# PE's order inside an attention half from a written table, single-tile value products, all projections before the first half

**Trace summary.** The page is one execution under the profiler, slowest core; times in us unless marked ns, Lnnn a source line. Parts: engine busy times, 40 slices in busy tenths (PEclk is TensorE's granted clock), DMA queues, the critical chain, the costliest instruction groups (busy, mean ns, idle before and its releaser), DMA issues. The chain is left out here.

```text
span 4689.2 us, 80714 instructions
## 1 busy us (share of the span) xinstructions
PE 4043.5 (86%) x32618; PEld 1705.8 (36%) x32618; DVE 3338.0 (71%) x5510; ACT 2769.3 (59%) x2997; POOL 156.5 (3%) x230
## 2 busy tenths in 40 slices
PE   5888888999998988887888888989888878888889
PEld 3322225545563322224332224633222233322236
DVE  5888884432047899995788886178999967888870
ACT  2777773211114788884577775147888855777751
POOL 1000000000000000000000000010000000000000
PEclk8999999999998999999999999989999998999999
DMA  2000000001000000000000001000000000000000
GB/s 60 10 14 14 15 14 21 17 16 37 0 7 19 12 17 17 16 13 15 14 13 16 14 15 34 7 15 17 17 14 14 17 11 15 14 15 14 14 25 18
DMA packets 87643, 78.37 MB, mean 17 GB/s; under 512 B 42514, under 2 KB 75747, under 8 KB 87272
## 3 DMA queue, kind: packets, MB, share of 16 engines
q1 hardware_dynamic: 87272, 73.21, 6.6%
HBM read 27.29 MB, written 2.10 MB: 6 GB/s over the span
## 5 line engine op out<-in xcount | busy, mean ns | idle before, releaser
L863 DVE TENSOR_REDUCE L2sat_mx<-L2sat_ring 128x2 f32<-128x1024 f32 (+1 forms) x672 | 621.9, 965 | 65.4 <-PE L2sat_ring L639 54.5
L863 DVE TENSOR_REDUCE L3sat_mx<-L3sat_ring 128x2 f32<-128x1024 f32 (+1 forms) x672 | 621.9, 965 | 65.4 <-PE L3sat_ring L639 54.5
L769 ACT ACTIVATE L3sat_p<-L3sat_s,L3sat_alpha 128x1024 f32<-128x1024 f32 x512 | 543.5, 1113 | 116.7 <-PE L3sat_s L661 114.8
L769 ACT ACTIVATE L2sat_p<-L2sat_s,L2sat_alpha 128x1024 f32<-128x1024 f32 x512 | 543.5, 1113 | 116.7 <-PE L2sat_s L661 114.8
L863 DVE TENSOR_REDUCE L0at_mx<-L0at_ring 128x2 f32<-128x802 f32 (+1 forms) x672 | 508.4, 789 | 103.1 <-PE L0at_ring L639 101.6
L863 DVE TENSOR_REDUCE L2cat_mx<-L2cat_ring 128x2 f32<-128x802 f32 (+1 forms) x672 | 508.0, 789 | 98.9 <-PE L2cat_ring L639 97.6
L863 DVE TENSOR_REDUCE L3cat_mx<-L3cat_ring 128x2 f32<-128x802 f32 (+1 forms) x672 | 508.1, 789 | 98.1 <-PE L3cat_ring L639 96.8
L769 ACT ACTIVATE L3cat_p<-L3cat_s,L3cat_alpha 128x1024 f32<-128x1024 f32 (+1 forms) x416 | 447.4, 1112 | 154.1 <-PE L3cat_s L661 154.1
L769 ACT ACTIVATE L2cat_p<-L2cat_s,L2cat_alpha 128x1024 f32<-128x1024 f32 (+1 forms) x416 | 447.3, 1112 | 153.9 <-PE L2cat_s L661 153.8
L769 ACT ACTIVATE L0at_p<-L0at_s,L0at_alpha 128x1024 f32<-128x1024 f32 (+1 forms) x416 | 447.3, 1112 | 153.5 <-PE L0at_s L661 153.3
L639 PE MATMUL L3sat_ring<-L3sat_k,L3sat_q 49*128 49x512 f16 x1024 | 258.6, 391 | 85.6 <-DVE L3sat_mx L863 74.2
(11 more groups left out here) (519 smaller groups left out, 5014.3 us busy)
## 6 DMA issues: line engine op xcount, KB each, us to landing
L2sat_k<-L2s_part SPq DMA_DIRECT2D x96, 64.0 KB, 2.4
L3sat_k<-L3s_part SPq DMA_DIRECT2D x96, 64.0 KB, 2.3
L0at_k<-L_part SPq DMA_DIRECT2D x96, 50.0 KB, 2.2
L2cat_k<-L2c_part SPq DMA_DIRECT2D x96, 50.0 KB, 2.2
L3cat_k<-L3c_part SPq DMA_DIRECT2D x96, 50.0 KB, 2.2
L_w<-in_L_xcond_e_w SPq DMA_DIRECT2D x3, 1536.0 KB, 11.2
L0at_q<-L_part SPq DMA_DIRECT2D x192, 16.0 KB, 1.8
L2sat_q<-L2s_part SPq DMA_DIRECT2D x192, 16.0 KB, 1.8
```

Of the source, the lines that this page charges most:

```text
L769: nc.scalar.activation(b.p[0:rows, pair % 2, kt % 2, :, :], b.s[0:rows, unit % 2, :, :], ACT.Exp, scale=b.alpha[0:rows, 2:3]).then_inc(s.p ...
L863: nc.vector.tensor_reduce(b.mx[:, gr.job % 2, gr.at:gr.at + gr.count], b.ring[:, gr.bank:gr.bank + gr.count, 0:WIDE], AX.X, ALU.max).then_ ...
```

**Starting point.**

| | before |
|---|---|
| median of 3 runs | 4695.54 us |
| profiled execution, its span | 4690.98 us, 4689.2 us |
| granted TensorE clock, mean of the span | 0.959 |
| PE busy | 4043.5 us (86%) |
| DVE busy | 3338.0 us (71%) |
| ACT busy | 2769.3 us (59%) |
| POOL busy | 156.5 us (3%) |

**Computes.**

```python
qkv = x_norm @ W_qkv + b_qkv                      # 16 heads of 16
attn_w = jax.nn.softmax(jnp.einsum('bhqd,bhkd->bhqk', q, k) * scale, axis=-1)
attn_out = jnp.einsum('bhqk,bhkd->bhqd', attn_w, v)
```

**Change tried.** PE's order within a half is written out as a string, one for 13 and one for 16 key tiles: S is one tile's scores of the second pass, V one tile's value product, A two chunks in banks 0 and 1, B one chunk in bank 2, M the transpose of the next half's maxima, O that of the last half's output. Value products are made for one key tile instead of two, one tile (13) or two tiles (16) behind; `p` becomes four buffers of one tile, instead of two of a pair. All sixteen blocks are projected in the lead, spread by cost among its chunks; GpSimd splits ten of them there, and no late projection is left. ACT issues half of the first head's loads from its own queue, after its first six evacuations.

```diff
+TURNS = {13: "ASBVASBVASSBVAOVASSBVABSAVBVASSBVASBVASMVASBVSAVV",
+         16: "SBVASVBSASBVASBVSAVSBAVSVABSVSAVSBVAVVMASSOVAVBSSAVBVAS"}
+BEHIND = {13: 1, 16: 2}
...
+    scored, weighed, normed = 0, -BEHIND[NT], 0
     for j in range(JOBS):
...
+        for turn in TURNS[NT]:
+            if turn == "S":
+                order.append(("score", *divmod(scored, NT)))
+                scored += 1
+            elif turn == "V":
+                if weighed >= 0:
+                    order.append(("weigh", *divmod(weighed, NT)))
+                weighed += 1
+            elif turn == "M":
+                if j + 1 < JOBS:
+                    group("max", j + 1, 0, 1, 2)
+            elif turn == "O":
+                if j:
+                    group("out", j - 1, 0, 1, 2)
+            elif count["chunk"] < total:
+                chunks(0 if turn == "A" else 2)
...
-                ("p", [P, 2, 2, 2, BANK], F32), ("late", [P, 2, BANK], F32), ("mx", [P, 2, CHUNKS], F32), ("nm", [P, 2, CH], F32),
+                ("p", [P, PB, 2, BANK], F32), ("mx", [P, 2, CHUNKS], F32), ("nm", [P, 2, CH], F32),
...
+        def load_first(eng, o):
+            eng.wait_ge(s.q_rows, 2)
+            eng.wait_ge(s.k_rows, 4)
+            eng.wait_ge(s.hi_early, HALF // 2)
+            eng.wait_ge(s.lo_early, HALF // 2)
+            load_keys(eng, 0, o)
+            eng.wait_ge(s.hi_early, EARLY)
+            eng.wait_ge(s.lo_early, EARLY)
+            load_queries(eng, 0, 0, o)
...
-            def weigh(j, pr):
-                h, last = j // 2, min(2 * pr + 2, NT)
-                pe.wait_ge(s.probs, j * NT + last)
-                if pr == 0:
+            def weigh(j, kt):
+                h, rows = j // 2, tiles[kt][1]
+                pe.wait_ge(s.probs, j * NT + kt + 1)
+                if kt == 0:
...
+            def exponential(j, kt):
+                unit, rows = j * NT + kt, tiles[kt][1]
+                act.wait_ge(s.scores, 2 * (unit + 1))
+                if unit >= PB:
+                    act.wait_ge(s.pv, unit - PB + 1)
+                nc.scalar.activation(b.p[0:rows, unit % PB, :, :], b.s[0:rows, unit % 2, :, :],
+                                     ACT.Exp, scale=b.alpha[0:rows, 2:3]).then_inc(s.probs, 1)
...
+            for at in range(EARLY):
+                evacuate(at)
+            load_first(act, TILE2)
+            if n % P:
+                act.wait_ge(s.v_set, 1)
+            for at in range(EARLY, len(pieces)):
+                evacuate(at)
             act.wait_ge(s.lo_early, EARLY)
-            act.wait_ge(s.lo, HALF - EARLY)
...
+            act.wait_ge(s.lo, 2 * HALF - EARLY)
+            for what, i, kt in order:
+                if what == "score":
+                    exponential(i, kt)
+                elif what == "weigh" and kt == NT - 1:
+                    copy_acc(i)
```

More of the change, by code:

```diff
@@ L349, in _ @@
                 mm.then_inc(s.turned, 1)
-Group = namedtuple("Group", "kind job at count bank order incs after after_act")
-def plan(NT, JOBS, CHUNKS, late, first_piece, leading):
-    AHEAD = 16
[L361 to L372, removed]
-        else:
[L374 to L419, removed]
-    for j in range(JOBS):
[L421 to L443, removed]
@@ new lines, with plan, group, chunks @@
+Group = namedtuple("Group", "kind job at count bank order incs after")
+TURNS = {13: "ASBVASBVASSBVAOVASSBVABSAVBVASSBVASBVASMVASBVSAVV",
+         16: "SBVASVBSASBVASBVSAVSBAVSVABSVSAVSBVAVVMASSOVAVBSSAVBVAS"}
+BEHIND = {13: 1, 16: 2}
+def plan(NT, JOBS, CHUNKS, pieces):
+    AHEAD = 16
+    total = JOBS * CHUNKS
+    groups, order = [], []
+    count = {"order": 0, "incs": 0, "chunk": 0}
+    held = {0: None, 2: None}
+    def group(kind, job, at, n, bank):
+        count["incs"] += n
+        order.append(("group", len(groups), 0))
+        groups.append(Group(kind, job, at, n, bank, count["order"], count["incs"], held[bank]))
+        held[bank] = count["order"]
+        count["order"] += 1
+    def chunks(bank):
+        job, at = divmod(count["chunk"], CHUNKS)
+        n = min(1 if bank else 2, CHUNKS - at)
+        group("chunk", job, at, n, bank)
+        count["chunk"] += n
+    owed, of_all, done = 0.0, sum(cost for _, cost in pieces) / (CHUNKS + AHEAD), 0
+    left, bank, maxed = list(pieces), 0, None
+    while count["chunk"] < CHUNKS + AHEAD:
+        if maxed is None and count["chunk"] >= CHUNKS + 6 and bank:
+            group("max", 0, 0, 1, 2)
+            maxed = 0
+        else:
+            chunks(bank)
+        bank = 2 - bank
+        while left and of_all * count["chunk"] >= owed + left[0][1]:
+            owed += left[0][1]
+            order.append(("piece", left.pop(0)[0], 0))
+    order += [("piece", at, 0) for at, _ in left]
+    scored, weighed, normed = 0, -BEHIND[NT], 0
+    for j in range(JOBS):
+        for turn in TURNS[NT]:
[14 more added lines that the diff above has]
+                chunks(0 if turn == "A" else 2)
+    order += [("weigh", *divmod(i, NT)) for i in range(weighed, JOBS * NT)]
+    group("out", JOBS - 1, 0, 1, 2)
+    return groups, order
@@ L451, in attention @@
     NT = len(tiles)
-    PAIRS = -(-NT // 2)
     JOBS = 2 * NH
@@ L466, in attention @@
     EARLY = HALF - 2
[L467 to L471, removed]
+    pieces = ([("block", i) for i in range(EARLY + 4)] + [("value", t) for t in range(NT)]
+              + [("block", i) for i in range(EARLY + 4, 2 * HALF)])
+    FIRST = EARLY + 4
+    mixed = list(range(FIRST, FIRST + 4)) + [at for pair in zip(range(FIRST + 4, len(pieces) - 6), range(len(pieces) - 6, len(pieces))) for at in pair]
+    mixed += [at for at in range(FIRST, len(pieces)) if at not in mixed]
+    pieces = pieces[:FIRST] + [pieces[at] for at in mixed]
+    PB = 4
+    groups, order = plan(NT, JOBS, CHUNKS, [(at, 2 if pieces[at][0] == "block" else 1) for at in range(FIRST, len(pieces))])
     last_chunk = {gr.job: gr.order for gr in groups if gr.kind == "chunk"}
@@ L487, in attention @@
         LOAD = 6 * 16
-        wabs = b.p[:, 0, :, :, :].rearrange("p a b c -> p (a b c)").rearrange("p (j k d) -> p j k d", j=2 * KC, k=KC)[:, 0:2]
+        wabs = b.p[:, 0, :, :].rearrange("p a b -> p (a b)").rearrange("p (j k d) -> p j k d", j=2, k=KC)
         def full(i):
-            if i >= HALF:
-                return b.late[:, i % 2, 0:blocks[i][3]]
-            return b.p[:, 1 - i // 4 % 2, i % 4 // 2, i % 2, 0:blocks[i][3]]
+            at = (i + 4) % (2 * PB)
+            return b.p[:, at // 2, at % 2, 0:blocks[i][3]]
         def half_of(i, which):
@@ L498, in half_of, with load_keys @@
             return part[:, m, j, which, c0:c0 + cs]
-        def load_keys(sp, h):
+        def load_keys(eng, h, o):
             of = slice(h % 8 * DH, (h % 8 + 1) * DH)
[L502 to L505, removed]
@@ L507, in load_queries @@
-        def load_queries(sp, h, half):
+            eng.dma_start(b.k[o:o + DH, h % 2, 0:n], part[of, h // 8, 0, 0, 0:n]).then_inc(k_in[h % 2], 16)
+            eng.dma_start(b.k[o + DH:o + 2 * DH, h % 2, 0:n], part[of, h // 8, 0, 0, 0:n]).then_inc(k_in[h % 2], 16)
+            eng.dma_start(b.k[o + LOWROWS:o + MROWS, h % 2, 0:n], part[of, h // 8, 0, 1, 0:n]).then_inc(k_in[h % 2], 16)
+        def load_queries(eng, h, half, o):
             of = slice(h % 8 * DH, (h % 8 + 1) * DH)
             to = slice(half * BANK, (half + 1) * BANK)
[L510 to L513, removed]
+            c0 = half * QROWS + (BANK if o else 0)
+            eng.dma_start(b.q[o:o + DH, h % 2, to], part[of, h // 8, 1, 0, c0:c0 + BANK]).then_inc(q_in[h % 2][half], 16)
+            eng.dma_start(b.q[o + DH:o + 2 * DH, h % 2, to], part[of, h // 8, 1, 1, c0:c0 + BANK]).then_inc(q_in[h % 2][half], 16)
+            eng.dma_start(b.q[o + LOWROWS:o + MROWS, h % 2, to], part[of, h // 8, 1, 0, c0:c0 + BANK]).then_inc(q_in[h % 2][half], 16)
@@ L532, in _ @@
                         sp.dma_start(b.k[o + MASKROW:o + MASKROW + 1, r, 0:n], mask_row).then_inc(s.mask_in, 16)
[L533 to L540, removed]
+            load_first(sp, 0)
+            load_keys(sp, 1, 0)
+            load_keys(sp, 1, TILE2)
             sp.wait_ge(s.hi, HALF - EARLY)
             sp.wait_ge(s.lo, HALF - EARLY)
-            load_queries(sp, 0, 1)
-            load_queries(sp, 1, 1)
+            for h, half in ((0, 1), (1, 0), (1, 1)):
+                load_queries(sp, h, half, 0)
+                load_queries(sp, h, half, TILE2)
             for other in also:
@@ L554, in _ @@
                     sp.wait_ge(s.scores, 2 * NT * 2 * (h - 1))
-                    load_keys(sp, h)
-                    load_queries(sp, h, 0)
-                    load_queries(sp, h, 1)
+                    for o in (0, TILE2):
+                        load_keys(sp, h, o)
+                    for half in range(2):
+                        for o in (0, TILE2):
+                            load_queries(sp, h, half, o)
             sp.wait_ge(s.m_in, 32 * JOBS)
@@ L587, in values @@
                 if h >= 2:
```

(92 more changed lines are left out.)

**Predicted.** It took no single engine as the limit: PE and DVE wait for each other through the three-bank ring. 135 + 20 + 20 - 25 = 150 us less gave 4545 us, 8 in 10 between 4430 and 4680.

**Outcome.** New time over old: 0.9653, so faster.

The changed kernel takes 4528.53 us (median of 4 runs, 4523.7 to 4537.56) against 4693.34 us of the kernel before in the same comparison: ratio 0.9653, 95% interval 0.9633 to 0.9672, 165 us less.

The account below looks back on a forecast made before the run.

Parts of the forecast that it names:

- Idle time to win: In PE's and DVE's waits for each other: 45 us won in each of three 13-tile stages, 135 us.
- The bound: In the five attention stages, at most about 430 us can go, if DVE never waited again for PE's chunks.
- The reason given for it: In the three-bank ring, a pair's value product holds PE 1.00 us while a free bank stays empty; a single 0.57 us.
- The cost of single products: On PE, 0.14 us for each pair undone: 27 us a 13-tile stage, 36 us a 16-tile one, 153 us in all.
- The 16-tile stages: In the two stages with 16 key tiles, PE and DVE both nearly full: 10 us won each, 20 us.
- The late projections: The eight late blocks cost PE about the same in the lead as within the halves.
- The leads: ACT's later evacuations and GpSimd's ten splits lengthen each stage's lead: 5 us a stage, 25 us against the gain.
- the two queues: First loads from two queues halve PE's 8.06 us wait before the first chunk: 4 us in five stages, 20 us.

**Why the prediction came out right, and which of its steps did not.**

The prediction was 4545 us (4430 to 4680), and 4528.5 us were measured. Its sum, 150 us, met the 165 us, but the terms did not all hold, and the total was met in part by luck.

Some words first. A stage's halves are its work from the first to the last exponential, its lead is the work before that, and L2cat is one of the three stages with 13 key tiles. A chunk is one step of the first pass; PE writes it to the ring of three PSUM banks and DVE takes its maxima from there. The old order spreads the chunks evenly over places that were cut for products in pairs; the table is the written order.

The main cause: with one value product per key tile, in an order laid out for it, PE refills the ring sooner and DVE waits less for chunks, in the stages with 13 key tiles. With the changed lead but the old order and pairs the kernel took 4669.3 us; with single products and the table 4528.5 us, and L2cat's halves went from 607.5 to 563.3 us. Neither part does this alone. Single products on the old order took 4690.3 us, the table with pairs 4849.5 us (part of that is a wait for `p` buffers in the stages with 16 tiles, but L2cat's halves too were longer, 618.6 us), single products on a plain even rule 4589.5 us. So of the 141 us, 80 come with single products on an order even for them, and 61 from the written table. DVE's waits for chunks in 400 us of L2cat (2300 to 2700 us; us in total, times, longest) show it, in this order: old order with pairs, old order with singles, even rule with singles, table with singles.

```profile
DVE L2cat_mx L855 <- PE L2cat_ring L648: 42.6, 129, 1.6
DVE L2cat_mx L855 <- PE L2cat_ring L648: 41.1, 129, 0.7
DVE L2cat_mx L855 <- PE L2cat_ring L648: 29.4, 109, 0.4
DVE L2cat_mx L825 <- PE L2cat_ring L618: 23.9, 55, 0.9
```

A second cause, which the prediction does not name, is TensorE's granted clock: with pairs it was at the lower of its two levels for 54.4 us of L2cat's halves, in the changed kernel for 25.9 us. By the estimate in the last section that is 11 of the 44.2 us won there, and 41 of the 144 us in the three stages with 13 tiles.

- Idle time to win. The bound was the ring's waits, and 45 us were forecast for each stage with 13 tiles. Order and products, with the clock, gave 44.2 us in L2cat and 144 us in the three. PE's idle time between first and last exponential of L2cat fell from 91.5 us before the change (618.9 less 527.4 busy) to 39.3 us (563.3 less 524.0).
- The reason given for it, that a pair holds PE for 1.00 us while a free bank stays empty, failed as it stands. Halving the product on the old order left DVE 129 waits for chunks, as with pairs. PE's own wait for DVE's maxima did fall, from 84.3 to 51.0 us in L2cat, but the single products filled that time. L2cat's halves became 11.6 us shorter, no more than the higher clock accounts for, and those of a stage with 16 tiles 26.7 us longer. The shorter product needs the chunks spread to match.
- The cost of single products was put at 27 us of PE a stage (13 tiles) and 36 us (16 tiles). The busy time of the products rose by 28.7 us (236.1 to 264.8) and 47.6 us (275.2 to 322.8). The first was met, the second was larger by a third.
- The 16-tile stages were to win 10 us each by the order. This step failed: against the old order with pairs the table costs 3.7 us in the first of them (671.8 to 675.5). The 8 us by which its halves are shorter than before come from the late projections that left them (11.7 us).
- The late projections were counted as neutral. They were not: with them in the lead and all else in the halves as before, the halves of the five stages were 49.8 us shorter and the leads 26.1 us longer.
- The leads were to lose 4 us by the two queues and gain 5 us by the extra work, 1 us net a stage. They grew by 30.4 us over five stages, 6 us each. The cause is one wait: GpSimd waited for the values before its last six splits, and the first exponential for those splits (10.8 us in L3cat). With the splits ahead of that wait the kernel took 4472.1 us, and a lead of 76.5 us took 65.1 us.
- The two queues won somewhat less than the 4 us: the first chunk of a lead came 1.1 to 3.8 us earlier, 13.5 us in five stages where 20 were forecast, and no run separates the queues from what else changed in the lead. In L3cat the twelve first transfers were issued from 3863.66 to 3871.18 us before (7.5 us) and from 3760.88 to 3766.00 us after (5.1 us). The Trainium skill, DMA: Bandwidth & Descriptors, section "Issuing engines are not separate DMA queues", says that issuing from several engines at once saves only the sequencer's time of issue. The trace agrees: the 2.4 us saved are no more than the 3.5 us that six such issues took on one queue, and single issues were not shorter on two (0.51 to 0.87 us, against 0.53 to 0.59 us).

The luck in the total: the order and the products gave 144 us with 13 tiles, where 135 were forecast, and lost 8 us with 16, where 20 were to be won; the late projections, put at nothing, gave 50 us in the halves; and the leads, put at 5 us, took 30.

What stays open: which feature of the table gives its 61 us over the even rule. Exchanging its scores and products cost 208 us, so the places matter, but that run also put a wait for the accumulator into each half. Why the clock falls more often with pairs is open too.

The Trainium skill, Perfetto Trace Analysis, section "Optimization Strategy", says that the same gap repeated on an engine can mean too little SBUF or PSUM for the next tile. Here DVE's gap for a chunk came 137 times in 400 us of L2cat before. The ring kept its three banks, and in the same stretch there were 129 gaps with the changed lead alone and 55 with the order and the single products too, so most of these gaps went without more PSUM.

**What to carry to other kernels.**

When two engines feed each other through a ring of few buffers, cut the longest piece of work between two refills and lay out the order anew in the same step: here either alone gave little or a loss, and a plain rule, even at the new grain, gave 80 of the 141 us. Before a gain is put down to the order, compare stretches at the same granted clock: here that took the whole gain away from single products on the old order. When work is moved into a prologue, look at every wait in the program of the engine that gets it: a wait that was harmless ahead of two copies held up the six splits put behind it, for 56 us in all. Judge a stage near its limit by itself: single products on the old order made a stage with 13 tiles 11.6 us shorter and one with 16 tiles 26.7 us longer.

**What the runs showed of the hardware that was not expected.**

The granted clock of TensorE gave part of the gain, and PE's idle share alone does not explain it. The stretches view gives, for L2cat from first to last exponential, length, busy time of PE, weight loads, DVE, ACT and GpSimd, granted clock, DMA share and GB/s, first with the old order and pairs:

```profile
2254.50:2862.00 607.50, 516.19 (x5197) 176.43 (x5197) 502.31 (x824) 452.12 (x446) 5.08 (x14) 0.96 0.06 13
```

then with single products on that order:

```profile
2269.20:2865.10 595.90, 531.15 (x5206) 155.00 (x5206) 503.20 (x825) 464.49 (x447) 5.08 (x14) 0.99 0.06 13
```

The clock's records in the trace show only two levels, 1.2 and 2.4 GHz. In the first stretch the lower one was granted ten times, for 54.4 us in all; in the second once, for 15.5 us; in the changed kernel twice, for 25.9 us. These are 100 us at the upper level in the same three runs:

```profile
2394.00:2494.00 100.00, 84.29 (x884) 29.36 (x884) 88.27 (x147) 75.54 (x75) 1.09 (x3) 1.00 0.08 17
2394.00:2494.00 100.00, 88.96 (x884) 26.19 (x884) 88.27 (x147) 77.85 (x76) 0.73 (x2) 1.00 0.06 12
2394.00:2494.00 100.00, 93.69 (x948) 28.98 (x944) 94.46 (x158) 80.84 (x81) 1.08 (x3) 1.00 0.07 16
```

and three stretches of the run with pairs that are almost all at the lower one:

```profile
2504.00:2511.00 7.00, 6.93 (x48) 2.14 (x48) 3.49 (x8) 2.94 (x3) 0.00 (x0) 0.55 0.00 0
2582.00:2589.00 7.00, 6.36 (x44) 1.92 (x43) 3.98 (x7) 3.52 (x4) 0.00 (x0) 0.51 0.01 2
2370.00:2377.00 7.00, 6.88 (x47) 1.84 (x43) 4.27 (x7) 4.03 (x4) 0.00 (x0) 0.53 0.14 33
```

At the upper level pairs and singles on the old order did the same: 884 matmuls, 88.27 us of maxima. With the table DVE made 94.46 us, 7% more. At the lower level it made 11.7 us of maxima in 21 us, where the upper level's pace gives 18.5: some 37% of the time was lost. So an estimate, from these rows: L2cat lost 20 us to the clock with pairs, 6 us with singles on the old order or on the even rule (15.5 us low), and 10 us in the changed kernel. That is all of the 11.6 us between the first two, about 14 of the 25.7 us of the even rule, and about 11 of the 44.2 us of the changed kernel.

What sets the clock is not shown. In the middle of L2cat (2310 to 2700 us) the run with the old order and pairs and the one with the table's scores and products exchanged had PE idle for the same share, 15% (330.88 and 331.46 us busy of 390), and were granted 0.96 and 0.99. So idle share alone does not set it. What stood before some of the falls is shown: in the changed kernel the clock fell once in the middle of each of the three stages with 13 tiles, for 13.7, 10.2 and 6.8 us, each time within 1.3 us of the end of the stage's longest wait for queries (1.71, 1.95 and 1.84 us). This is L2cat's; the clock fell at 2292.1 us:

```profile
2292.27 0.49 PE L618 MATMUL L2cat_ring<-L2cat_k,L2cat_q 49*128 49x401 f16 x1 [1.95 <-DMA L2cat_q<-L2c_part]
```

The wait at the end of the lead had the same sequel: PE stood idle 11.3 us before L2cat's first product, and the first 15.6 us of the halves ran at the lower level. With GpSimd's splits ahead of its wait these were at the upper level, and the halves took 557.7 in place of 563.3 us.
